# A vision tower's attention and ternary feed-forward on one core: products ahead of scores, a last step of its own, the hidden values turned by DMA

## The edit

1. Steps 2 to 6: the 27 products of the output projection's first half all come ahead of the 108 scores. Before, nine came ahead and each of the others was followed by six scores. The second half's products are spread a little later over the step.
2. The last step has a function of its own on every engine. The shares' turning DMAs are issued ahead of the move of the y of group 6; that y lies in the queries' memory, in place of the y of group 7. Slot -9 stays in the first half of the step; slots -7 to -4 go between the last group's values, slot -8 between the halves.
3. The quantised hidden values (128x1024, 16 bits) are turned by a DMA into one of two buffers, in place of eight transposes on TensorE and a copy on ScalarE that takes the offset 1536 off. The offset now stays in the values, and a ninth product with the column sums of the ternary weights takes it off in PSUM. These sums are computed once.
4. The copy of the turned inputs (xqT) goes from VectorE to ScalarE. Two small VectorE operations (xabs, xscale) are tensor_tensor with a broadcast column in place of tensor_scalar.
5. GpSimd's normalisation adds the negated mean in place of subtracting the mean; its copy of the patches multiplies by one twice.

```diff
-            OUT_PARTS = (2, 2, 2, 2, 2, 3, 6, 8)
+            OUT_PARTS = (0, 2, 2, 2, 3, 4, 6, 8)
+            SLOTS_BY_VALUE = {0: (-7,), 1: (-6,), 3: (-5,), 5: (-4,)}
+            OUT_BY_VALUE = (4, 4, 4, 3, 3, 3, 3, 3)
...
             def y_of(g):
-                return y if g < GROUPS - 1 else y_last
+                return y_last if g == GROUPS - 2 else y
...
                 pipeline(step, lambda: move_q(0))
+                turn_shares(GROUPS - 1)
+                move_z(GROUPS - 2)
                 move_z(GROUPS - 1)
-                for t in range(TILES):
-                    k, w = divmod(t, GRID)
-                    sp.wait_ge(final, t + 1)
-                    sp.dma_start(out_rows[k * P:(k + 1) * P, w, :], h[:, place(t), :]).then_inc(stored, 16)
+                for s in range(TILES + 3):
+                    if tile_in(s):
+                        sp.wait_ge(hq_done, s + 1)
+                        if s >= 2:
+                            sp.wait_ge(down_psum, s - 1)
+                        sp.dma_start_transpose(hqT[s % 2], hq[s % 2]).then_inc(hq_turned[s % 2], 16)
+                    t = s - 3
+                    if tile_in(t):
+                        k, w = divmod(t, GRID)
+                        sp.wait_ge(final, t + 1)
+                        sp.dma_start(out_rows[k * P:(k + 1) * P, w, :], h[:, place(t), :]).then_inc(stored, 16)
...
-                def out_first(g, after_q):
+                def out_first(g):
+                    pe.wait_ge(q_lo, QN * (g + 3) + LC)
                     for n in range(3 * LC):
                         out_product(g, 0, n)
-                        if after_q and n >= LEAD:
-                            for k in range(6 * (n - LEAD), 6 * (n - LEAD + 1)):
-                                score(g + 3, k)
...
+                    if tile_in(s - 1):
+                        pe.wait_ge(hq_turned[(s - 1) % 2], 16 * ((s + 1) // 2))
...
                         for n in range(NI):
-                            mm = pe.transpose(bank[:, n * P:(n + 1) * P], hq[:, n * P:(n + 1) * P], ident16[:, :])
-                        mm.then_inc(hq_turned, 1)
+                            pe.matmul(ps[:, DOWN_BANK, 0:C], hqT[(s - 1) % 2][:, n, :], wdT[:, n, :], start=(n == 0), stop=False)
+                        pe.matmul(ps[:, DOWN_BANK, 0:C], offset16[:, :], wd_sum[:, :], start=False, stop=True).then_inc(down_psum, 1)
...
+                def last_step(g):
+                    for n in range(3):
+                        turn(g - 1, n)
+                    for i in range(G):
+                        values(g - 1, i, False)
+                        if i == 5:
+                            slot(-9)
+                        if i == 6:
+                            v_turn(g)
+                    for i in range(G):
+                        out_second(g - 2, i)
+                    for n in range(3):
+                        turn(g, n)
+                    for i in range(G):
+                        values(g, i, True)
+                        if i == 0:
+                            pe.wait_ge(out_kept, 2 * (g - 2))
+                        for n in range(sum(OUT_BY_VALUE[:i]), sum(OUT_BY_VALUE[:i + 1])):
+                            out_product(g - 2, 0, n)
+                        for n in SLOTS_BY_VALUE.get(i, ()):
+                            slot(n)
...
-                        nc.scalar.activation(hqT[:, :, :].rearrange("p n t -> p (n t)"), ps[:, HQ_BANK, :].bitcast(F16),
-                                             ACT.Identity, bias=unmagic16[:, 0:1]).then_inc(hqT_done, 1)
...
-                        dve.tensor_scalar(xabs[:, p % 2, :], xmax[:, :], EPS, None, ALU.max).then_inc(in_steps, 1)
+                        dve.tensor_tensor(xabs[:, p % 2, :], xmax[:, :], eps[:, 0:1].to_broadcast([P, 2]), ALU.max).then_inc(in_steps, 1)
...
-                        dve.tensor_scalar(xscale[:, p % 2, :], xinv[:, :], 127.0, None, ALU.mult).then_inc(in_steps, 1)
...
+                        dve.tensor_tensor(xscale[:, p % 2, :], xinv[:, :], most_whole[:, 0:1].to_broadcast([P, 2]), ALU.mult).then_inc(in_steps, 1)
...
-                    pool.tensor_scalar(xn[:, p % 2, i, :], tile_of(2 * p + i), mv[:, p % 2, i, 0:1], rstd[:, p % 2, i:i + 1],
-                                       ALU.subtract, ALU.mult).then_inc(xn_done, 1)
+                    pool.tensor_scalar(xn[:, p % 2, i, :], tile_of(2 * p + i), less_mean[:, p % 2, i:i + 1], rstd[:, p % 2, i:i + 1],
+                                       ALU.add, ALU.mult).then_inc(xn_done, 1)
```

More of the change, by code:

```diff
@@ L92, in vit_tower @@
         wuT = sb("wuT", [P, KC, I], BF16)
-        wdT = sb("wdT", [P, NI, C], BF16)
+        wdT = sb("wdT", [P, NI, C], F16)
+        ones16 = sb("ones16", [P, P], F16)
+        offset16 = sb("offset16", [P, P], F16)
+        wd_sum = sb("wd_sum", [P, C], F16)
         qbias = sb("qbias", [P, LC], F32)
@@ L505, in vit_tower @@
             rstd = sb("rstd3", [P, 2, 2], F32, two)
+            less_mean = sb("less_mean3", [P, 2, 2], F32, two)
             xmax = sb("xmax", [P, 2], F32, two)
@@ L582, in vit_tower @@
             hq_done = sem("hq_done")
-            hq_turned = sem("hq_turned")
-            hqT_done = sem("hqT_done")
+            hq_turned = [sem(f"hq_turned{n}") for n in range(2)]
+            wd_summed = sem("wd_summed")
+            wd_sum_kept = sem("wd_sum_kept")
             down_psum = sem("down_psum")
@@ L612, in pipeline @@
                     prologue()
-                for g in range(GROUPS):
-                    step(g, g >= 1, g >= 2, g < GROUPS - 1)
+                for g in range(GROUPS - 1):
+                    step(g, g >= 1, g >= 2)
             PAIRS3 = TILES // 2
             IS, US, SS = 4, 3, 4
-            IN_BANK, GATE_BANK, UP_BANK, HQ_BANK, DOWN_BANK = 3, 4, 6, 2, 0
+            IN_BANK, GATE_BANK, UP_BANK, DOWN_BANK = 3, 4, 6, 0
             LATE_OUT = GROUPS - 2
@@ L640, in out_bank @@
             def out_bank(g, m):
-                return 1 if g > LATE_OUT else m
+                return 2 if g > LATE_OUT and m == 0 else m
             def y_of(g):
-                return y if g < GROUPS - 1 else y_last
+                return y_last if g == GROUPS - 2 else y
             def early(g, n):
@@ L707, in move_z @@
                     sp.wait_ge(y_rest_lo, g + 1)
+                    if g == GROUPS - 2:
+                        sp.wait_ge(z_moved, 16 * LC * g)
                     for c in range(LC):
@@ L840, in out_second @@
                 def out_second(g, i):
-                    if i == 0:
+                    if i == 1:
                         if early(g, 1):
                             pe.wait_ge(ow_split, 3)
+                            pe.wait_ge(wd_sum_kept, 1)
                         else:
@@ L881, in turn_ternary, with sum_down_weights @@
                         mm.then_inc(ffn_turned, 1)
+                def sum_down_weights():
+                    pe.wait_ge(ffn_kept, 6)
+                    for n in range(NI):
+                        mm = pe.matmul(ps[:, 1, 0:C], ones16[:, :], wdT[:, n, :], start=(n == 0), stop=(n == NI - 1))
+                    mm.then_inc(wd_summed, 1)
                 def project(t, banks, weights):
@@ L908, in slot @@
                         project(s + 1, UP_BANK, wuT).then_inc(up_psum, 1)
[L909 to L917, removed]
                     p = pair_at(s, 4)
@@ L949, in slot, with step @@
                         project(s + 3, GATE_BANK, wgT).then_inc(gate_psum, 1)
[L950 to L956, removed]
+                    for part in LATE_OUTS.get(s, ()):
+                        late_out(*part)
+                    if tile_in(s - 1):
+                        pe.wait_ge(hq_turned[(s - 1) % 2], 16 * ((s + 1) // 2))
+                        if s >= 2:
+                            pe.wait_ge(down_kept, s - 1)
+                        else:
+                            pe.wait_ge(out_kept, 2 * LATE_OUT)
                         for n in range(NI):
-                            mm = pe.transpose(bank[:, n * P:(n + 1) * P], hq[:, n * P:(n + 1) * P], ident16[:, :])
-                        mm.then_inc(hq_turned, 1)
-                def step(g, has_values, has_out, has_q):
+                            pe.matmul(ps[:, DOWN_BANK, 0:C], hqT[(s - 1) % 2][:, n, :], wdT[:, n, :], start=(n == 0), stop=False)
+                        pe.matmul(ps[:, DOWN_BANK, 0:C], offset16[:, :], wd_sum[:, :], start=False, stop=True).then_inc(down_psum, 1)
+                def step(g, has_values, has_out):
                     def q(c):
-                        if has_q:
-                            q_chunk(g + 1, c, not early(g, 3))
+                        q_chunk(g + 1, c, not early(g, 3))
                     if has_values:
@@ L980, in step @@
                             turn_ternary(i)
+                        if early(g, 1) and i == 5:
+                            sum_down_weights()
                         if has_out:
                             out_second(g - 2, i)
```

(146 more changed lines are left out.)

84 lines of the change are left out of this document (44 added, 40 removed).

## The computation

```python
h = patches(x) @ tok_W
n = layernorm(h)
kv = n @ latent_w + latent_b                          # keys and values, 72 wide
q = einsum('btc,hcl->bhtl', n, Wd_w) + Wd_b           # 16 heads of 72
attn = softmax(causal(einsum('bhtl,bsl->bhts', q, kv) / sqrt(16)))
y = einsum('bhts,bsl->bhtl', attn, kv)
h = h + heads_joined(y) @ out_w + out_b
n = layernorm(h)
act_quant: q = clip(round(x * s), -128, 127) / s,  s = 127 / max(|x|, 1e-5) of each token
weight_quant: round(w / mean|w|) clipped to -1..1, times mean|w|
g, u = act_quant(n) @ ternary(w_gate).T, act_quant(n) @ ternary(w_up).T
h = h + act_quant(relu(g)**2 * u) @ ternary(w_down).T
```

## Where the time went without the edit

| what | value |
|---|---|
| time, median of 3 runs | 417.99 us (417.69 to 418.82) |
| profiled execution, its own time | 418.33 us |
| its span | 416.5 us |
| busy over the span | TensorE 322.6, VectorE 308.0, ScalarE 255.3, GpSimd 168.4 us |
| 234.10 to 257.80 us (one attention step) | TensorE 21.52, VectorE 19.24, ScalarE 15.19, GpSimd 4.15 us busy of 23.70 |
| 285.00 to 313.00 us (end of the last step, last values) | TensorE 17.19, VectorE 17.03, ScalarE 16.37, GpSimd 8.57 us busy of 28.00 |
| 346.00 to 367.00 us (feed-forward) | TensorE 15.03, VectorE 18.96, ScalarE 17.04, GpSimd 17.72 us busy of 21.00 |

### One profiled run, no edit

The page is one execution under the profiler, slowest core; times in us unless marked ns, Lnnn a source line. Parts: engine busy times, 40 slices in busy tenths (PEclk is TensorE's granted clock), DMA queues, the critical chain, the costliest instruction groups (busy, mean ns, idle before and its releaser), DMA issues.

```text
span 416.5 us, 8577 instructions
## 1 busy us (share of the span) xinstructions
PE 322.6 (77%) x3153; PEld 244.1 (59%) x3153; DVE 308.0 (74%) x755; ACT 255.3 (61%) x441; POOL 168.4 (40%) x214
## 2 busy tenths in 40 slices
PE   0799979385939678897998989775949986776974
PEld 0699979254628465775767577653626554443542
DVE  2278977665988888777787978868544999998782
ACT  2165557637473837576384758637645578788785
POOL 1776876330311203011120301115406468888572
PEclk9999989777786959999999999996779999999899
DMA  8958600022223347372834636260254000000001
GB/s 298 349 127 303 229 2 0 2 66 65 61 68 66 104 135 142 106 175 82 169 110 139 148 108 176 84 163 0 63 117 129 2 15 25 27 25 28 25 28 63
DMA packets 50313, 41.89 MB, mean 101 GB/s; under 512 B 24672, under 2 KB 49504, under 8 KB 49760
## 3 DMA queue, kind: packets, MB, share of 16 engines
q1 hardware_dynamic: 49984, 41.25, 35.0%
q10 hardware_dynamic: 288, 0.10, 0.2%
HBM read 13.55 MB, written 2.36 MB: 38 GB/s over the span
## 4 chain that ended last, share of the span: by engine, by line
PE 25%; DVE 19%; ACT 13%; DMA 7%; issue 6%; SPq 6%; POOL 3%; ACTq 0%; DVEq 0%; POOLq 0%
PE ps L758 8%; SPq L709 6%; DMA z_memory<-y 5%; PE ps L836 4%; DVE qt_memory L1264 3%; PE ps L886 3%; PE ps L783 3%; ACT ap_rows L1107 2%; DVE total L1215 2%; PE ps L916 2%; ACT qt_memory L1071 2%; DVE hmax L1267 2%; PE ps L820 2%; DVE y L1248 2%; DVE qp L1165 2%
## 5 line engine op out<-in xcount | busy, mean ns | idle before, releaser
L836 PE MATMUL ps<-z_memory,ow_hi 128*128 128x288 f16 x288 | 65.9, 293 | 3.3 <-DMA z_memory<-y 3.2
L1421 POOL TENSOR_TENSOR e<-s,top 128x64 f32<-128x64 f32 (+4 forms) x40 | 18.5, 496 | 120.4 <-DVE top L1208 120.4
L1014 ACT ACTIVATE qp<-ps,qbias 128x288 f16<-128x288 f32 x72 | 36.1, 501 | 28.0 <-PE ps L758 27.6
L1394 POOL TENSOR_TENSOR xnT_lo<-xnT_hi 128x1024 f32<-128x1024 f32 x18 | 34.1, 1893 | 41.3 <-ACT xnT_hi L1050 36.9
L1248 DVE TENSOR_TENSOR y<-ps,y 72x512 f16<-72x512 f32 x56 | 37.7, 674 | 14.3 <-ACT y L1033 14.2
L758 PE MATMUL ps<-xnT_hi,wq_hi 128*128 128x288 f16 x144 | 44.4, 308 | 4.6 <-DVE qp L1165 2.3
L783 PE MATMUL ps<-kst,qt_memory 72*128 72x8 f16 (+3 forms) x768 | 30.4, 174 | 20.7 <-DVE qt_memory L1179 20.7
L758 PE MATMUL ps<-xnT_lo,wq_hi 128*128 128x288 f16 x144 | 43.8, 304 | 0.0
L758 PE MATMUL ps<-xnT_hi,wq_lo 128*128 128x288 f16 x144 | 43.7, 304 | 0.0
L1165 DVE SCALAR_TENSOR_TENSOR qp<-ps,qbias,qp 128x288 f16<-128x288 f32 x72 | 36.6, 509 | 8.7 <-ACT qp L1014 8.2
L783 PEld LDWEIGHTS ps<-kst,qt_memory 72*128 72x128 f16 x768 | 27.9, 99 | 24.9 <-issue 22.9
(11 more groups left out here) (167 smaller groups left out, 895.9 us busy)
## 6 DMA issues: line engine op xcount, KB each, us to landing
qT_memory<-qp SPq DMA_DIRECT2D x72, 144.0 KB
z_memory<-y SPq DMA_DIRECT2D x63, 144.0 KB
xr<-in_x_dram SPq DMA_DIRECT2D x2, 2304.0 KB, 11.7
xr<-in_x_dram SPq DMA_DIRECT2D x2, 1152.0 KB, 8.7
out_dram<-h SPq DMA_DIRECT2D x18, 128.0 KB, 1.7
z_memory<-qT_memory SPq DMA_DIRECT2D x9, 144.0 KB
wd<-in_L_attn_Wd_w_dram SPq DMA_DIRECT2D x2, 576.0 KB
z_memory<-in_L_attn_out_w_dram SPq DMA_DIRECT2D x9, 128.0 KB
```

Of the source, the lines that this page charges most:

```text
L836: mm = pe.matmul(ps[:, out_bank(g, m), 0:GT], w[:, c, m * P:(m + 1) * P], z[:, g % 2, c, part, :], start=(n == 0), stop=(n == 3 * LC - 1))
L1014: nc.scalar.activation(qp[:, c, 0, :].rearrange("p (r w) -> p r w", w=GRID), by_row(ps[:, Q_BANKS[c % 2], 0:GT]), ACT.Identity, bias=qbias ...
L1394: pool.tensor_tensor(square[:, s % 2, :], relu[:, s % 2, :], relu[:, s % 2, :], ALU.mult).then_inc(square_done, 1)
```

## Measured

New time over old: 0.9647, so faster.

The changed kernel takes 403.79 us (median of 4 runs, 402.84 to 404.63), the kernel before 418.4 us beside it: a ratio of 0.9647, 95% interval 0.9613 to 0.9680, or about 14.6 us less. The profiled execution took 403.51 us over a span of 401.7 us. Operations of VectorE cut the span into stages; "mask" is the moment at which VectorE begins to mask a group's scores, so it ends their products.

What follows compares the result with a forecast made beforehand. TensorE was taken as nearly full in the attention steps, a serial hand-over as bounding the join, VectorE the feed-forward. 5 + 6 + 4.5 = 15.5 us off 418 gave 402 us, between 391 and 413, faster with 0.90.

Steps and rivals of the forecast that it cites:

- 5 us from the attention steps: Attention steps: products ahead of the scores partly fill the 1.2 us wait for query tiles, about 1 us less in each of five.
- 6 from the join: Join: turning DMAs queued first land about 10 us earlier; slots among the last values give part back, net 6 us.
- 4.5 from the feed-forward and the rest: Feed-forward and patch stage: lighter VectorE work and quicker GpSimd normalising, less the longer drain, net 4.5 us.
- 5.5: Feed-forward: lighter VectorE passes and the copy moved to ScalarE save about 0.45 us a tile over a dozen tiles, 5.5 us.
- the 4.7 reckoned: Feed-forward: the DMA turning the hidden values has about 4.7 us to landing, hidden by two buffers until the last tile.
- 2.5: Last feed-forward tile: the DMA turning the hidden values adds about 2.5 us there.
- The feared case: Feed-forward: turning DMA outlasts a tile's period, TensorE waits before every down product, 0.8 us a tile, 420 us; slower 0.07.
- the small passes' forecast: Feed-forward: VectorE's xabs and xscale, almost 0.5 us each on the mean, take perhaps 0.2 in the new form.
- the patch stage's 1.5 us: Patch stage: quicker GpSimd normalising may give 1.5 us.

## Afterwards

### Why the forecast time came out and its reasons only in part

The forecast was 402 us, faster, as 5 us from the attention steps, 6 from the join and 4.5 from the feed-forward and the rest; 403.79 us was measured against 418.4. The time came out because errors of both signs met, which is luck in part: steps 2 to 6 gave 1.4 us in place of 5, step 0 took 3.6 us that nothing was set down for, and the join and the feed-forward together gave 17.1 us (131.3 to 114.3) where 6 and 5.5 had been reckoned.

**The main causes.** The last step's new order and the DMA that turns the hidden values. With the last step alone the old kernel took 413.7 us (ratio 0.9852, about 6 us, between 4 and 8.5 by its interval); with the DMA turn alone undone the changed kernel took 409.2 us in place of 403.8 (ratio 0.9750 against 0.9647, about 4.3 us). The rest of the 14.6 us is divided among parts too small to be resolved one by one: undoing VectorE's passes gave a ratio of 0.9683, putting GpSimd's subtraction back 0.9663, and the intervals of both overlap the whole change's.

**The attention steps: the step of the prediction that failed.** It reckoned 1 us less in each of five steps, because the 27 products ahead would fill TensorE's wait for the query tiles. They do: the 1.24 us wait is gone and the scores run undivided. But steps 2 to 6 together fell from 122.5 to 121.1 us only, 1.4 us in place of 5. At a granted clock of 1.00 they took 23.7 to 24.5 us before and 23.5 to 23.8 us after. ScalarE now stands 1.8 to 3.2 us in steps 3 to 6 at the first copy of y, for the DMAs that empty the buffer of the y before; it stood 0.3 to 1.4 us in the old kernel. The time that TensorE won was handed to a second ring of the same length: nine DMA issues of about 0.65 us, a landing, the copies of y, and again. With only five of the nine chunks moved, steps fell to 22.25 us in the new order, and with the old order the last two, at a clock of 1.00, stayed at 23.70. The one step with a clear gain points the same way: in step 2 ScalarE stands at most 0.4 us for those DMAs in the new order, and the step took 24.1 to 24.8 us in the four kernels with the new order and all nine chunks, 26.0 and 26.2 us in the two with the old one. Step 4 gave 1.4 us back: 25.9 us at a granted clock of 0.93, in place of 24.5 at 1.00. The prediction had looked at the wait that ended the scores and not at the wait that comes next when this one is shortened; that wait stood in the old trace, in each of steps 2 to 6.

**Step 0: a cost that the prediction left out.** The offset that stays in the hidden values is taken off by the ternary weights' column sums, and these are eight products in the first step. TensorE reaches them 2.15 us before VectorE has kept the weights, and the query products that stand behind them in its list come late; ScalarE waits 3.72 us for them. The step takes 28.2 us in place of 24.7, and 24.4 with the DMA turn and its sums taken out again. The wait of 2.15 us and the 1.46 us of the eight products add up to the 3.6 us. So 3.6 us of the DMA turn's gain is given back where nobody looks for it.

**The join: right in its mechanism, its size split.** Forecast was 6 us net, because the shares' turning DMAs are issued ahead of the moves of y and the early slots go among the last values. The join went from 50.1 to 41.0 us, and to 40.8 in the kernel that has the new last step alone, so it owes nothing to the quicker passes of the other engines. Of these 9 us 27 products, about 3 us, were only moved behind the first hidden product: the feed-forward of that kernel took 84.2 us in place of 81.2. The net is the 6 us of the forecast. The parts of the last step were not run one by one. One sign that the DMA queue counts: in the old kernel with only five of the nine chunks of y moved, the shares' turning DMAs started 24.1 us after the last mask in place of 29.0, and the join took 47.2 us.

**The feed-forward: right in sign, wrong in cause.** The prediction put 5.5 us down to a lighter VectorE, which had the most busy time, and gave the DMA turn the part of a cost. It was the other way round. The feed-forward fell from 81.2 to 73.2 us; with the turn back on TensorE, and VectorE's and GpSimd's parts kept, it took 84.1 us, the same as with the last step alone. So VectorE's and GpSimd's changes shortened nothing while the turn was on TensorE, and about 1.4 us each beside the DMA (74.6 us with either undone, each read from one profiled execution). What the DMA takes away is a coupling: in TensorE's fixed order the eight transposes of a tile stand behind ScalarE's quantising, ScalarE's copy behind the transposes, and later products behind both. TensorE stood 9.0 us for the quantised values, and VectorE 9.2 us for what TensorE did afterwards; with the DMA the first wait is gone, with 1.9 us of waits for the DMA in its place, and the second is 1.3 us. An engine that is busy 70 of 81 us need not be what sets the pace: of the 8.0 us, 5.3 came out of VectorE's idle 10.8 us and 2.7 out of its work, about the copy of the turned inputs. Whether the transposes' place in TensorE's list, ScalarE's copy or the single buffer weighed most is not separated, since the run undid all three.

**The sizes.** The DMA lands in 2.7 to 3.4 us where the chain of waits shows it, not the 4.7 reckoned, and adds 1.2 us to the drain, not 2.5. The feared case, TensorE waiting for it before every down product, did not come: 1.9 us in the whole feed-forward. xabs took a mean of 620 ns in the new form and 474 in the old one in the feed-forward, so the small passes' forecast, 0.2 us each, failed for it; the median of xscale did fall, from 449 to 161 ns. Of the patch stage's 1.5 us nothing is shown: the first mask came at 103.8 us before and 102.5 after, but at 102.2 in the kernel that had the old patch stage and only the new last step, and anywhere from 101.0 to 103.2 in kernels with the new patch stage, though GpSimd's copies there fell from 2.14 to 0.84 us in the changed one.

### What to carry to other kernels

When a wait is to be filled, look for the ring that stands next to it. Here a wait of 0.3 to 1.4 us for another releaser stood in the same steps, and shortening the first wait mostly lengthened this one. Work that an in-order engine does between two hand-overs (a transpose between two copies) can cost more by its waits on both sides than by its busy time; moved to a DMA with two buffers it gave back more here than the lighter passes of the busiest engine. And a correction term that such a move needs has a place of its own in some engine's list: it should stand where its input is long ready, which no run here has tried.

### What the runs showed of the hardware

In two places GpSimd's form of an operation mattered by more than a factor of two. The same copy of 128x768 values took 2137 ns as a multiplication with one constant and 838 ns with two; the normalising of 128x256 in the feed-forward took 1.22 us with the mean subtracted and 0.56 us with its negated column added, and 1.23 us again in the changed kernel with the subtraction alone put back. First the kernel before, then the changed one (the copy from the groups of GpSimd in the first 84 us; the normalising from the view of its line, with the shortest, median and longest in ns):

```profile
L238 POOL TENSOR_SCALAR xo<-xr 128x768 f32<-128x768 f32 x17 | 36.3, 2137 | 10.6 <-PE ps L422 10.6
...
L1386 POOL TENSOR_SCALAR qt_memory<-h,mv,rstd x18: 1209/1220/1267, 282.9 to 378.4; 128x256 f32<-128x256 f32 x18
```

```profile
L245 POOL TENSOR_SCALAR xo<-xr 128x768 f32<-128x768 f32 x17 | 14.2, 838 | 25.6 <-PE ps L436 25.6
...
L1460 POOL TENSOR_SCALAR qt_memory<-h,less_mean,rstd x18: 552/557/585, 292.1 to 366.3; 128x256 f32<-128x256 f32 x18
```

A VectorE operation on two values a lane can last until GpSimd's operation ends. In the changed kernel's timeline xabs and xscale end at 331.87 and 332.80 us, GpSimd's two operations beside them at 331.85 and 332.78; the shortest of each took 0.16 us.

```profile
329.96 1.89 POOL L1468 TENSOR_TENSOR xnT_lo<-xnT_hi 128x1024 f32<-128x1024 f32 x1 [3.60 <-ACT xnT_hi L1088]
...
330.88 0.99 DVE L1363 TENSOR_TENSOR xabs<-xmax,eps 128x2 f32<-128x2 f32 x1
...
332.06 0.72 POOL L1484 TENSOR_TENSOR h<-h,qp 128x256 f32<-128x256 f32 x1
332.11 0.69 DVE L1369 TENSOR_TENSOR xscale<-xinv,most_whole 128x2 f32<-128x2 f32 x1
```

The Trainium skill, page "SBUF — State Buffer", section "Who interferes with whom", says that a VectorE instruction with two inputs in SBUF contends with a GpSimd instruction that reads SBUF, and that the shared pair of ports is an exclusive lock. The trace agrees: both pairs of ends fall together within 0.02 us.
